# Ten layers on eight sequences: expert jobs of two turns each, deeper weight rings, stores issued by ScalarE, gathers and scatters in other places

**Trace summary.** The page is one execution under the profiler, slowest core; times in us unless marked ns, Lnnn a source line. Parts: engine busy times, 40 slices in busy tenths (PEclk is TensorE's granted clock), DMA queues, the critical chain, the costliest instruction groups (busy, mean ns, idle before and its releaser), DMA issues.

```text
span 2016.7 us, 28287 instructions
## 1 busy us (share of the span) xinstructions
PE 1490.2 (74%) x10068; PEld 1203.7 (60%) x10068; DVE 1007.9 (50%) x2968; ACT 871.9 (43%) x2493; POOL 390.0 (19%) x379
## 2 busy tenths in 40 slices
PE   4577587687977876979787768888296877877771
PEld 3466465475766563857665747666274665756661
DVE  4633567653166476532665666226356573164114
ACT  1122346464355364643454554534245564352330
POOL 1031113411000225010003251000504231001033
PEclk8689698888988887989888879898597987988996
DMA  8175010000000000000000000000000001010672
GB/s 301 66 214 182 12 58 1 1 1 1 0 1 1 1 1 1 1 1 1 1 1 1 1 1 1 1 0 1 31 2 1 1 1 32 1 41 11 185 216 71
DMA packets 45354, 73.00 MB, mean 36 GB/s; under 512 B 4576, under 2 KB 31584, under 8 KB 44704
## 3 DMA queue, kind: packets, MB, share of 16 engines
q1 hardware_dynamic: 42144, 64.90, 10.2%
q0 software_dynamic: 3072, 6.30, 1.0%
HBM read 57.03 MB, written 14.16 MB: 35 GB/s over the span
## 4 chain that ended last, share of the span: by engine, by line
PE 52%; DVE 22%; ACT 7%; issue 7%; POOL 5%; DMA 5%; SPq 2%; DVEq 0%; POOLq 0%
PE P L640 47%; DMA region<-in_l 3%; DVE scr L531 3%; DVE tiny L1918 3%; PE P L895 2%; POOL region L2459 2%; ACT scr L1473 1%; POOL sorted_in L2449 1%; DVE scr L1983 1%; PE P L877 1%; ACT opr L1372 1%; POOL rstd L2384 1%; DVE scr L1990 1%; PE P L652 1%; DVE scr L1968 1%
## 5 line engine op out<-in xcount | busy, mean ns | idle before, releaser
L640 PE MATMUL P<-scr,region 128*128 128x128 f32 (+2 forms) x1312 | 259.7, 354 | 55.5 <-DMA region<-in_l 33.3
L640 PEld LDWEIGHTS P<-scr,region 128*128 128x128 f32 (+1 forms) x1312 | 218.3, 201 | 94.1 <-DMA region<-in_l 41.1
L640 PE MATMUL P<-scr 128*128 128x64 f32 (+4 forms) x2112 | 219.2, 348 | 18.5 <-ACT scr L1473 8.2
L640 PE MATMUL P<-opr 128*128 128x256 f32 (+1 forms) x896 | 190.0, 329 | 42.9 <-ACT opr L1379 29.7
L2384 POOL TENSOR_TENSOR rstd<-ve,const 128x2 f32<-128x2 f32 x64 | 45.4, 710 | 883.5 <-DVE ve L1699 873.8
L640 PEld LDWEIGHTS P<-opr 128*128 128x128 f32 x896 | 155.1, 223 | 71.0 <-issue 56.9
L640 PEld LDWEIGHTS P<-scr 128*128 128x128 f32 (+2 forms) x2112 | 163.9, 157 | 56.0 <-issue 17.4
L640 PE MATMUL P<-opr,constr 128*128 128x256 f32 x512 | 110.9, 312 | 66.4 <-DVE scr L1909 65.7
L2000 DVE CUSTOM_DVE_ANT_0 scr<-P,const,tiny 128x128 f32<-128x128 f32 (+1 forms) x256 | 96.5, 414 | 85.6 <-PE P L640 84.9
L640 PE MATMUL P<-region,scr 128*128 128x128 f32 (+1 forms) x1064 | 137.2, 277 | 2.7 <-DVE scr L2176 1.6
L1435 ACT ACTIVATE scr<-scr,tiny 128x128 f32<-128x128 f32 (+1 forms) x256 | 114.4, 448 | 52.8 <-DVE tiny L2000 51.0
(11 more groups left out here) (229 smaller groups left out, 2858.0 us busy)
## 6 DMA issues: line engine op xcount, KB each, us to landing
region<-in_l SPq DMA_DIRECT2D x47, 384.0 KB, 3.9
region<-in_l SPq DMA_DIRECT2D x30, 578.0 KB, 5.0
sorted_out<-scr SPq DMA_DIRECT2D x76, 64.0 KB, 3.2
sorted_in<-scr SPq DMA_DIRECT2D x7, 512.0 KB, 5.5
region<-in_l SPq DMA_DIRECT2D x1, 3114.0 KB, 18.8
region<-in_l SPq DMA_DIRECT2D x1, 2816.0 KB, 9.4
small<-in_small SPq DMA_DIRECT2D x1, 2588.0 KB, 12.4
region<-in_stage SPq DMA_DIRECT2D x1, 1792.0 KB, 8.6
```

What stands on the lines that cost most here:

```text
L640: return pe.matmul(out_, lhsT, rhs, start=start, stop=stop)
```

**Starting point.**

- time, median of 3 (lowest to highest): 2019.67 us (2018.64 to 2020.32)
- profiled execution, its own time / span of the trace: 2018.73 us / 2016.7 us
- TensorE matmul busy: 1490.2 us (74%)
- VectorE / ScalarE / GpSimd busy: 1007.9 / 871.9 / 390.0 us
- mean granted TensorE clock: 0.844
- chain that ended last, shares: PE 52%, DVE 22%, ACT 7%, issue 7%, POOL 5%, DMA 5%, SPq 2%

**Task.**

```python
x = _layernorm(x + _L0_attn_ref(x, L0_attn_W))
x = _layernorm(x + _L0_ffn_ref(x, gate_w, ...))     # h = relu(x @ w1[e] + b1[e]); y = h @ w2[e] + b2[e]
x = _layernorm(x + _L1_attn_ref(x, ...))            # latent attention
x = _layernorm(x + _L1_ffn_ref(x, ...))             # two layers of local attention and MLP
x = _layernorm(x + _L2_attn_ref(x, ...))            # linear attention
x = _layernorm(x + _L2_ffn_ref(x, ...))
x = _layernorm(x + _L3_attn_ref(x, ...))
x = _layernorm(x + _L3_ffn_ref(x, ...))             # shared + sum over 2 chosen e: silu(x @ Wg.T) * (x @ Wu.T) @ Wd.T
return x
```

**Change tried.** The two mixtures are cut into jobs of two turns each. The rings hold eight sets (first mixture) and six (second) in one region of memory that both mixtures, and later the weights of other layers, share, so these weights are loaded later. Stores are issued on ScalarE's queue two tiles behind. For the second mixture VectorE instead of ScalarE copies the result out of PSUM. Sequences are loaded before the constants, clearing is waited for per job, and some set-up moves into the schedule of phase 0. Job 1 is gathered by GpSimd at unit 16 and summed at unit 216 of phase 1; job 2 is scattered at unit 16 of turn 2; the sums of job 2 lie beside the last tiles of job 3; job 3 is gathered, summed, normed and stored one sequence after another.

```diff
-JOBS = ((1, (0,)), (1, (1, 2, 3)), (7, (0, 1, 2)), (7, (3,)))
+JOBS = ((1, (0, 1)), (1, (2, 3)), (7, (0, 1)), (7, (2, 3)))
-RING1, RING7 = 4, 4
+RING1, RING7 = 8, 6
+NORMS = [2 * len(turns) if n == len(JOBS) - 1 else 1 for n, (m, turns) in enumerate(JOBS)]
+FIRST_NORM = [sum(NORMS[:n]) for n in range(len(JOBS) + 1)]
...
+TURN = sum(length for _, _, length, *_ in PHASES[1])
...
         # sync
-            sp.dma_start(const[:, :], const_in).then_inc(s_const, 16)
-            sp.dma_start(stage, stage_in).then_inc(s_stage, 16)
             for s in S2:
                 load_x(0, s)
+            sp.dma_start(const[:, :], const_in).then_inc(s_const, 16)
+            sp.dma_start(stage, stage_in).then_inc(s_stage, 16)
...
-                                 zeros[:, 0:m, :]).then_inc(s_cleared, 16)
+                                 zeros[:, 0:m, :]).then_inc(s_cleared[n], 16)
...
-            sp.dma_start(l3_weights, l3_in).then_inc(s_w3, 16)
-            sp.dma_start(shared_weights, l7_in[0, :, :]).then_inc(s_shared, 16)
...
-                for k, (n, i) in enumerate(tiles):
-                    store(n, i)
-                    if k + ahead < len(tiles):
-                        load_expert(*tiles[k + ahead])
-                    if k == at:
-                        load_sorted(a + 1)
+                for n, i in tiles[ahead:]:
+                    if (n, i) == (a + 1, 2):
+                        load_sorted(n)
+                    load_expert(n, i)
...
-            two_jobs(0, RING1, 4)
+            two_jobs(0)
+            sp.wait_ge(s_y_in, FIRST_TILE[2])
+            sp.dma_start(l3_weights, l3_in).then_inc(s_w3, 16)
+            for s in S2:
+                sp.wait_ge(x1[s], len(JOBS[0][1]))
+            sp.dma_start(l5_weights, l5_in).then_inc(s_w5, 16)
             for s in S2:
                 sp.wait_ge(x1[s], TURNS)
-            sp.dma_start(l5_weights, l5_in).then_inc(s_w5, 16)
+            sp.dma_start(shared_weights, l7_in[0, :, :]).then_inc(s_shared, 16)
...
         # scalar, job(n)
-                def keep_y(i):
+                def store(i):
                     g = g0 + i
-                    act.wait_ge(s_y, g + 1)
-                    if g > 3:
-                        act.wait_ge(s_stored[g % 4], 16 * (g // 4))
-                    nc.scalar.copy(ys[7][g % 4], B[6 + g % 2][:, 0:128]).then_inc(s_y_in, 1)
+                    act.wait_ge(s_y_in, g + 1)
+                    act.dma_start(sorted_out[n][128 * i:128 * i + 128, :], ys[m][g % 4]).then_inc(s_stored[g % 4], 16)
...
-                    if i and m == 7:
-                        keep_y(i - 1)
+                    if i > 1:
+                        store(i - 2)
...
         # vector
+                    if m == 1:
+                        ins = v.tensor_tensor(ys[1][g % 4], B[6 + g % 2][:, 0:128], ring[1][slot(n, i)[0]][:, 1028:1156], ALU.add)
+                    else:
+                        ins = v.tensor_copy(ys[7][g % 4], B[6 + g % 2][:, 0:128])
...
-                sums, half = gather(last), TILES[n] // 2
+                sums, begin = gather(last), TILES[n] - 6
                 for i in job(n):
-                    if i >= half:
+                    if i >= begin:
                         next(sums, None)
-                    if i == half + 7:
-                        gathered(last)
+                gathered_all(last)
...
-            weave(turn, stages, 1, (later(1, 20),))
+            weave(turn, stages, 1, (later(1, 216),))
             weave(turn, stages, 2)
             for _ in job(2):
                 pass
-            for _ in job(3):
-                pass
-            for _ in gather(2):
-                pass
-            gathered(2)
-            for _ in gather(3):
-                pass
-            gathered(3)
+            both(3, 2)
+            last = [(3, i, t, s) for i, (t, s) in enumerate((t, s) for t in JOBS[3][1] for s in S2)]
+            for i in gather(3):
+                if i:
+                    gathered(*last[i - 1])
+            gathered(*last[-1])
...
         # gpsimd
-                if s == 1 and job_of(7, turn[s]) is not None:
-                    scatter(job_of(7, turn[s]))
+                if s == 1 and turn[s] == TURNS - 1:
+                    scatter(3)
...
-            def later(n, at):
-                yield at
-                collect(n)
-                yield at + 24
-                job_norm(n)
+            def later():
+                yield 16
+                collect(1)
+                yield 228
+                job_norm(1)
+                yield 2 * TURN + 16
+                scatter(2)
```

More of the change, by code:

```diff
@@ L78 @@
 AT_L3, AT_L5, AT_SHARED = 0, 2 * N_L3W, 2 * N_L3W + N_L5W
-N_REGION = 2 * N_L3W + N_L5W + N_L7W
-JOBS = ((1, (0,)), (1, (1, 2, 3)), (7, (0, 1, 2)), (7, (3,)))
+N_REGION = AT_SHARED + 8 * D
+JOBS = ((1, (0, 1)), (1, (2, 3)), (7, (0, 1)), (7, (2, 3)))
 CHOICES = {1: 1, 7: 2}
@@ L380, in room @@
             return ap.rearrange("p (a b) -> p a b", a=dims[0]) if len(dims) == 2 else ap
-        A3, A5 = l3_weights, l5_weights
-        ring = {1: [A5[:, N_L1W * r:N_L1W * r + N_L1W] for r in range(RING1)], 7: [A3[:, N_L7W * r:N_L7W * r + N_L7W] for r in range(RING7)]}
-        xs = [room(scr[0], 2048, TILES[0], 128), room(scr[1], 2048, TILES[1], 128), room(A5, 0, TILES[2], 128),
+        ring = {1: [room(region, N_L1W * r, N_L1W) for r in range(RING1)], 7: [room(region, N_L7W * r, N_L7W) for r in range(RING7)]}
+        after1, after7 = RING1 * N_L1W, RING7 * N_L7W
+        xs = [room(scr[0], 2048, TILES[0], 128), room(scr[1], 2048, TILES[1], 128), room(region, after7, TILES[2], 128),
               room(scr[1], 0, TILES[3], 128)]
[L386 to L389, removed]
+        got = [room(region, after1, GROUPS[0], 128), room(region, AT_SHARED, GROUPS[1], 128),
+               room(region, after7 + 128 * TILES[2], GROUPS[2], 128),
+               room(region, after7 + 128 * (TILES[2] + GROUPS[2]), GROUPS[3], 128)]
+        xsT = {1: [room(scr[0], 3968 + 512 * r, 512) for r in range(2)], 7: [room(scr[0], 2560 + 512 * r, 512) for r in range(2)]}
+        hid = {1: [room(scr[0], 512 * r, 4, 128) for r in range(3)], 7: [room(scr[0], 3584 + 256 * r, 2, 128) for r in range(3)]}
         gate7 = [room(scr[0], 4352 + 256 * r, 2, 128) for r in range(3)]
@@ L441, in build @@
         s_ranks, s_ranks_in, s_placed = (sem(n) for n in ("s_ranks", "s_ranks_in", "s_placed"))
-        s_cleared, s_scattered, s_got = sem("s_cleared"), sem("s_scattered"), sem("s_got")
+        s_scattered = sem("s_scattered")
+        s_cleared = [sem(f"s_cleared{n}") for n in range(len(JOBS))]
+        s_got = [sem(f"s_got{k}") for k in range(FIRST_NORM[-1])]
         s_xs = [sem(f"s_xs{n}") for n in range(len(JOBS))]
-        s_expert = {m: [sem(f"s_expert{m}_{r}") for r in range(R)] for m, R in ((1, RING1), (7, RING7))}
+        s_expert = [sem(f"s_expert{r}") for r in range(RING1)]
         s_xsT, s_xsT_in, s_z, s_za, s_zd, s_y, s_y_in = (sem(n) for n in ("s_xsT", "s_xsT_in", "s_z", "s_za", "s_zv", "s_y", "s_y_in"))
@@ L496, in groups, with slot @@
             return [(k, t, s, h) for k in range(CHOICES[m]) for t in turns for s in S2 for h in range(2)]
+        def slot(n, i):
+            m, use = JOBS[n][0], FIRST_TILE[n] + i
+            if m == 1:
+                return use % RING1, 16 * (use // RING1 + 1)
+            use -= FIRST_TILE[2]
+            r = use % RING7
+            return r, 16 * (len(range(r, FIRST_TILE[2], RING1)) + use // RING7 + 1)
         def choices(n):
@@ L564, in _, with clear @@
             sp.wait_ge(s_zeros, 1)
-            for n in range(len(JOBS)):
+            def clear(n):
                 for i in range(0, TILES[n], 8):
@@ L568, in _ @@
                     sp.dma_start(sorted_in[n][128 * i:128 * i + 128 * m, :].rearrange("(i p) d -> p i d", p=128),
-                                 zeros[:, 0:m, :]).then_inc(s_cleared, 16)
+                                 zeros[:, 0:m, :]).then_inc(s_cleared[n], 16)
+            for n in range(len(JOBS)):
+                clear(n)
             sp.dma_start(small[:, N_FIRST:], small_in[:, N_FIRST:]).then_inc(s_small, 16)
-            sp.dma_start(l3_weights, l3_in).then_inc(s_w3, 16)
-            sp.dma_start(shared_weights, l7_in[0, :, :]).then_inc(s_shared, 16)
             def load_expert(n, i):
@@ L576, in load_expert @@
                 slots = len(ring[moe])
-                use = g - (0 if moe == 1 else FIRST_TILE[2])
                 if i == 0:
                     sp.wait_ge(s_placed, n + 1)
-                if use >= slots:
+                if g - (0 if moe == 1 else FIRST_TILE[2]) >= slots:
                     sp.wait_ge(s_y_in if moe == 1 else s_y, g - slots + 1)
+                r, _ = slot(n, i)
                 e = sp.value_load(expert[0:1, g:g + 1], min_val=0, max_val=7)
                 if moe == 1:
-                    sp.dma_start(ring[1][use % slots], l1_in[bass.ds(e, 1), :, :].rearrange("o p f -> p (o f)")
```

(134 more changed lines are left out.)

2 lines of the change are left out of this document (1 added, 1 removed).

**After the run.** The kernel now needs 5.0% less time.

The changed kernel takes 1917.8 us (median of 4, 1915.2 to 1923.5) beside 2019.2 us of the kernel before (median of 4): ratio 0.950, 95% interval 0.948 to 0.952, so 101 us faster. The profiled execution took 1923.49 us with a span of 1921.6 us; it is the longest of the four, 5.7 us above the median.

A forecast was written before the change was run, and what follows sets the result against it. The prediction saw two kinds of time at stake: waits in which TensorE has nothing to do, and the expert tiles' pace. Gains summing to 101 us, less 6 us given back, made 1925 us, 1897 to 1958 us in 8 of 10 cases.

The forecast's parts named there:

- the pace of the tiles: Expert tiles of both mixtures: deeper rings and moved stores bring them near TensorE's own time, 14 us and 24 us gained.
- the wait behind job 1: 191 to 225 us: VectorE sat behind job 1's gathering; moving it 216 units later returns about 19 us.
- the scatter of job 2: 1408 to 1450 us: 24 scatters held GpSimd's queue; sixteen now go where GpSimd idles in turn 2, 29 us off.
- the start: First scatter waited for clearing until 36 us; earlier per-job clearing, but eight scatters instead of four between turns: 6 us off.
- the tail: After the last tile: 42 us becomes about 33 us with store, sixteen gathers, one sequence's norm and store; 9 us off.
- 6 us given back: Loss set against the gains: lower granted clock when TensorE rests less, and loads and stores sharing the DMA engines.
- the floor of the first mixture: First mixture's tiles: 3.1 us each before, to come near TensorE's own time, about 2.6 us a tile.
- the 1.65 us of matmul busy time: Second mixture's tiles: 1.65 us of matmuls in 2.3 us each before; about 1.75 us a tile expected after.
- the move by 216 units: Job 1's work on VectorE moved to 216 units later, claimed to return about 19 us of TensorE's waiting.
- its 33 us: Forecast tail: a store, sixteen gathers (20 us with gaps), one sequence's norm and store, about 33 us.
- The way to slower: ScalarE waits for VectorE's y before stores, over 1 us more per tile, 76 tiles: near 2035 us; slower given 0.03.

**Why the prediction was right, and where its steps were not.**

1925 us was forecast, with 1897 to 1958 us; 1917.8 us was measured. The gains forecast were 38 us for the pace of the tiles, 19 for the wait behind job 1, 29 for the scatter of job 2, 6 for the start and 9 for the tail, 101 us in all, less 6 us given back. Between the same events of the two traces they came out as 47.9, 18.9, 30.7, -1.2 and 2.5 us, with 5.0 us lost in the rest of turn 0. That the sum was so near is luck: errors of its steps cancelled.

**The main cause is the number of weight sets in flight.** With four sets in each ring the changed kernel took 1964.5 us, so eight and six are worth 46.7 of the 101 us. In the kernel before, a set of 578 KB landed in 4.8 us (median in jobs 0 and 1), a tile needs TensorE for 1.8 us, and it holds its set until its result is out, about two tiles later. By these figures one round of a slot is some 8.4 us (an estimate); four tiles cover 7.2 us, less than the round, and eight cover 14.3 us. The estimate is low: in the run with four sets the chain comes round every 10.6 to 10.8 us for four tiles, 2.7 us a tile instead of 1.8, which over 30 tiles is about what was lost there (24.7 us). Eight sets cover that as well.

Stores on ScalarE's queue gave 5 us more with deep rings (1922.9 us with them back on SyncE), at the edge of the uncertainty. With both put back the kernel took 1979.6 us, 61.8 us more. The Trainium skill, "Trainium Kernel Development and Optimization", Key Constraints, states that queues of several engines share the same 16 DMA engines and that several issuers only save issue time. The 5 us agree with a small gain. With four sets, though, the same move was worth 15 us (1964.5 against 1979.6 us). There a store that waits for its result stands ahead of the next load in the same queue; that this wait is the reason is read from the program's order, not from a run of its own.

**The pace of the tiles was forecast at 38 us and gave 47.9 us**: 14 us became 25.3 in the first mixture, 24 became 22.6 in the second. (The forecast's own products, 30 x 0.5 and 46 x 0.55, come to 15 and 25 us.) The step that failed is the floor of the first mixture, taken as 2.6 us a tile: the 30 tiles took 65.4 us, 2.2 us each with all waits, and four undisturbed tiles 7.15 us, 1.8 us each. Even the busy time of that stretch before, 68 us for 30 tiles, was below 2.6. In the second mixture the step was near, 0.5 us a tile, though both ends were some tenths off: 2.4 us before (forecast 2.3; its window of 72 us holds 30 tiles and not 31) and 1.9 us after (forecast 1.75). The floor there is lower too: four undisturbed tiles took 5.36 us, 1.34 us each, beside the 1.65 us of matmul busy time that the forecast used. The Trainium skill, "Trainium Kernel Development and Optimization", Performance Expectations, calls matmul busy time a bad metric for the distance to the roofline, as matmuls are pipelined; here that busy time overstated the floor by almost a quarter.

What is left in the second mixture is in part the load of the next job's sorted tiles: it takes 9.2 and 12.1 us of the chain between the jobs, but TensorE waited for it 0.8 us in jobs 0 and 1 and 8.2 us in jobs 2 and 3. Loaded earlier, it left the time at 1915.6 us, with a 5.1 us wait for weights in place of the 8.2 us. That points to the DMA engines, 80% busy or more in most slices there, rather than to the order; no run shows it by itself.

**The 19 us behind job 1 were a real wait, but not ended by what the prediction named.** VectorE waited 21.1 us for the gather and TensorE 19.8 us for VectorE, as forecast; the prediction gave the gain to the move by 216 units. With the sums back at unit 20 the kernel took 1915.6 us: nothing lost. The cause is a missing yield: the old generator did its first step, with the wait for the gather, before it named its place, so it stood at the very head of phase 1. With the yield left out again and the sums at unit 20 the changed kernel took 1933.5 us, 15.7 us more, and one yield in the old kernel gained 16.2 us (2002.0 us), where TensorE's longest wait for that line of VectorE fell from 19.8 to 2.2 us. The whole diff has it, in VectorE's part:

```diff
             def later(n, at):
+                yield at
                 for _ in gather(n):
+                    at += 2
                     yield at
-                    at += 1.5
```

**The scatter of job 2** was forecast at 29 us. Turn 3 became 35.3 us shorter and turn 2, where the scatter now runs, 4.6 us longer. The mechanism was right, and two parts make it. The place: with the smaller scatter back at the end of turn 1 the kernel took 1930.9 us, 13.1 us more. And its size: sixteen scatters instead of twenty-four, each 0.96 us and 0.3 us apart, are 10 us less; this part is read from the traces. The 4.6 us look like the scatter's own cost: turn 2 took 399.4 to 399.5 us in all seven traces that have it there, and 394.6 and 394.9 us in the two of the old placement. But the unchanged turn 1 took 394.2 to 399.5 us over all the traces, so that is not proof.

**The start was forecast 6 us shorter and came out 1.2 us longer.** The prediction took the clearing for the wait that ended last. The old chain shows it over at 36.2 us and the first scatter at 42.8 us, and GpSimd, idle for 11.7 us ahead of that scatter, was released by VectorE's placement of the tokens. So earlier clearing freed nothing, while the scatter between two turns grew from four pieces to eight (42.8 to 48.2 us before, 57.0 to 67.5 us after).

**The tail was forecast 9 us shorter and gained 2.5 us.** The gathers now start 2.6 us behind the last matmul instead of 15.4 us, and sixteen instead of eight take 10 us more. The failed step is the rest. Of its 33 us the forecast left 13, beside 20 for the gathers, for the store ahead of them and for landing, sum, norm and output of one sequence; they took 2.6 and 15.7 us. From the last gather to the end there had been 15.4 us for both sequences of the old job together. About half of either is the output's last store: 7.8 us from the last normed piece to the end, and 7.1 us before. Handling a sequence at a time did not shorten what follows the last gather; this is a comparison of the two traces, and no run isolates it.

**The 6 us given back** for the clock and for loads and stores sharing the DMA engines did not come as a lower clock: the mean granted clock was 0.844 before and 0.847 after. Landing did grow, from 4.8 to 6.2 us for a set in jobs 0 and 1, and what that cost was not measured by itself. The way to slower, ScalarE held up by its stores, did not show: moving them off it gained nothing and cost some 5 us.

Of the 101 us, runs so account for 61.8 (rings and stores), about 16 (the missing yield) and 13.1 (the scatter's place). Some 11 us are left, and this is a balance that no run isolates. The eight scatters fewer between turns (10 us) and the tail (2.5 us) add to it, while the start (1.2 us) and jobs that are 14 us slower than before once rings and stores are put back take from it. With each run uncertain by some 5 us, the terms do not close.

**What to carry to other kernels.**

Count the round of a ring slot (landing, and use until it is free) against the number of slots times the tile's undisturbed time, and take that time from back-to-back tiles, not from the busy time of a stretch with waits. Leave room: here the round so counted was 8.4 us and the measured one over 10.6 us. Time on the chain of waits is not yet time that TensorE loses: of 9.2 us there it waited 0.8. For a gap, read off which instruction stood at the head of the waiting engine's order; here one missing yield was worth 16 us, and the move by 196 units around it nothing that could be measured. A scatter or gather issued between stages holds its engine for its whole count (1.26 us each here), so put it where that engine's next work is far off.

**What the runs showed of the hardware that was not expected.**

In jobs 0 and 1 after the change, 40ths of the stretch (1.6 us) moved up to 416 GB/s (before 352), with a DMA share of 90% or more, and transfers landed later: 578 KB in 6.2 instead of 4.8 us, a 64 KB store in 5.5 instead of 4.0 us (medians of these stretches). The Trainium skill, "DMA: Bandwidth & Descriptors", Specifications, gives 435 GB/s as the fabric's ceiling; these peaks come within 5% of it, and slices of 1.5 us in the first 60 us of the same trace reach 442 GB/s, a little over it. TensorE's granted clock stayed at 0.95 in jobs 0 and 1 though it was busy 61.5 of 65.4 us there, against 0.93 with 67.3 of 90.7 us before. And a gather's time on GpSimd hardly changed with the load of the DMA engines: eight gathers at a DMA share of 1.00 (142 to 152 us) took 0.94 to 0.97 us each, sixteen at a share of 0.25 (1886 to 1906 us) 0.95 to 1.03 us.
